# Identity times a held weight, into unread PSUM banks, in three waits of TensorE between self- and cross-attention

## The chip, the cores and the metric

The kernel runs on one core of one Trainium2 chip. The metric is the device time of one execution in microseconds (us), the median of several; lower is better. TensorE does the matrix products, VectorE (DVE) and ScalarE (ACT) read what it leaves in PSUM, GpSimd (POOL) works on SBUF, and SyncE (SP) issues nearly all transfers.

## The reference, cut to what matters

One decoder layer, post-norm, on 16 batches of 100 tokens with 256 features, all in float32:

```python
x = _layernorm(x + _L0_attn_ref(x, ...))              # windowed self-attention, 4 groups of 64
x = _layernorm(x + _L0_xattn_ref(x, ctx_1024, ...))   # cross-attention, 16 heads of 16, 361 context rows per batch
x = _layernorm(x + _L0_ffn_ref(x, ...))               # 8 experts of 688, the best 2 of each token

# in the cross-attention
Q, K, V = proj(query, wq, bq), proj(key, wk, bk), proj(value, wv, bv)
energy = einsum('bhqd,bhkd->bhqk', Q, K) / sqrt(DIM_HEAD)
out = einsum('bhqk,bhkd->bhqd', softmax(energy), V)
```

## The kernel before, in words

There are three stages that run into each other. Self-attention goes over 8 pairs of batches (`PAIRS`, loop variable `g` from 0 to 8). Cross-attention goes over 16 batches (`ITER`, loop variable `i` from -1 on) and, within one, over 16 heads `h`. The experts follow. Each engine's instructions are written out by hand in one block per engine, and they run in that order; semaphores hold an engine back until another has done its part. No planner moves anything.

The change lies where self-attention ends and cross-attention begins. At `g == PAIRS` TensorE has left of self-attention the last pair of batches (pair 7): it turns the softmax's probabilities of each half with `turn_probs(7, 0)` and `turn_probs(7, 1)` (line L1577 of the profile), then weighs the values with them in `a_weigh_values(7)` (L1587), whose result VectorE normalises in `a_normalise(7)` (L2113 to L2124). In between stand the first products of cross-attention for batch 1: `keys(1, 0)` and `keys(1, 1)` (L1662) and `queries(1)` (L1670). `turn_x1` (L1599) turns the normalised result of a pair.

The next iteration, `i == -1`, holds the scores of batch 0: `query_scores(0, h)` (L1610) leaves 100 x 361 scores in one of two banks, and VectorE takes their row maximum in `maximum` (L2167), which TensorE has to wait for before it overwrites the bank: `query_scores` of a head waits for the maximum of the head two before it (`max_ok`). VectorE also splits batch 1's keys and queries into bf16 parts there (`first_part`, `rest`, `third_part`: L2174, L2179, L2184), and SP copies the parts to the score operands `st` with six transfers for each half (`stack`, L1280). `values(0, c)` (L1684) and one constant product (L1831) are TensorE's other work in that iteration. From `i == 0` on TensorE has scores of two kinds for every head (L1610 and L1621), and the keys, queries and values of later batches besides.

PSUM is the array `ps` of 8 banks. `B_PV + 1` is bank 7 and holds the second half of the weighed values until `a_normalise` has read it (`pv_rd`). `M1` is bank 1 and holds `keys(1, 1)` until ScalarE has copied it (`k_ev`). `ident` is the 128 x 128 identity and `wv_sb` the value weights of cross-attention, which stay in SBUF throughout. A float32 product written once in the code is two matmul records with a weight load each in the trace.

Of the kernel before, what the change touches and what calls it, by code (L numbers as in the profile page):

```python
# [17 lines left out]
NB, L, D = 16, 100, 256  # L18
# [8 lines left out]
PAIRS = NB // 2  # L27
# [452 lines left out]
def wait(eng, sem, count):  # L480

    if not isinstance(count, int) or count > 0:
        eng.wait_ge(sem, count)
# [618 lines left out]
def attention(nc, until_experts, ps, ident, x, xT, wqT, wqkvT, bqk, bqkv, wop, w2T, b2, cross, cross_sources, x1d, x1Td, ctxT,  # L1102
# [3 lines left out]
    with ExitStack() as ctx:  # L1106
# [3 lines left out]
        def sem(name):  # L1110
            return ctx.enter_context(nc.semaphore(name))
# [65 lines left out]
        pT_mm, pT_ev, a_pv_mm, a_rc_ok, pv_rd = sem("pT_mm"), sem("pT_ev"), sem("a_pv_mm"), sem("a_rc_ok"), sem("pv_rd")  # L1177
# [6 lines left out]
        B_QIN, B_QK, B_V, a_B_S, B_PV = 0, 1, 3, 4, 6  # L1184
# [33 lines left out]
        wq_sb, wk_sb, wv_sb, wo_sb, ws_sb = cross.wq, cross.wk, cross.wv, cross.wo, cross.ws  # L1218
# [19 lines left out]
        M0, M1, M2, B_O, B_S, B_T = 0, 1, 2, 3, 4, 6  # L1238

        def stages(i):  # L1240

            return 0 <= i + 2 < NB, 0 <= i + 1 < NB, 0 <= i < NB, 0 <= i - 1 < NB
# [3 lines left out]
        with nc.Block() as block:  # L1246
# [269 lines left out]
            def _(pe):  # L1516
# [137 lines left out]
                def keys(b, m):  # L1654
                    if m == 0:
                        wait(pe, cx_in[b % NX], 16 * (b // NX))
                        wait(pe, x2T_ev, b - 3)
                    else:
                        wait(pe, mT_ev[0], b - 1)
                        wait(pe, lg_ev, b - 4)  # L1660
                    for k in range(KC):
                        mm = pe.matmul(ps[:, M0 + m, 0:CTX], wk_sb[:, k, m * P:(m + 1) * P], cx[b % NX][:, k, :],  # L1662
                                       start=(k == 0), stop=(k == KC - 1))
                    mm.then_inc(k_mm, 1)

                def queries(b):
                    pe.wait_ge(x1T_in[b % 2], 16 * (b // 2 + 1))
                    for m in range(KC):
                        for k in range(KC):
                            mm = pe.matmul(ps[:, M2, m * L:(m + 1) * L], wq_sb[:, k, m * P:(m + 1) * P],  # L1670
                                           x1T_sb[b % 2][:, k, :], start=(k == 0), stop=(k == KC - 1))
                    mm.then_inc(q_mm, 1)
# [42 lines left out]
                def logits(b):  # L1715
# [8 lines left out]
                                       start=(k == 0), stop=(k == KC - 1))  # L1724
                    mm.then_inc(lg_mm, 1)

                lists = ps[0:VT, B_T + 1, 0:P]
                rank = ps[0:L, B_O, 0:(GROUPS[3][1] - GROUPS[3][0]) * E]

# [2 lines left out]
                for g in range(PAIRS + 1):  # L1732
                    if g < PAIRS:
                        qk(g, 0)
                        qk(g, 1)
                        if g == 0:
                            pe.wait_ge(w_in, N_W)
                            a_values(g)
                            for k in range(KC):
                                mm = pe.matmul(ps[:, B_PV, k:k + 1], wop_sb[:, k * P:(k + 1) * P], w2_sb[:, :],  # L1740
                                               start=True, stop=True)
                            mm.then_inc(weff_mm, 1)
                            pe.wait_ge(act_set, 1)
                        learned_window(g)
                        if g > 0:
                            a_values(g)
                    if g == 1:
                        pe.wait_ge(consts, 7)
                    if g == PAIRS:
                        pe.wait_ge(k_ev, 1)  # L1750
                        keys(1, 0)
                    if 1 <= g <= PAIRS:
                        turn_probs(g - 1, 0)
                    if g == PAIRS - 1:
                        pe.wait_ge(cross_in, 16 * cross.LOADS)
                        pe.wait_ge(dx_ev, PAIRS)
                        keys(0, 0)
                    if g == PAIRS:
                        pe.wait_ge(q_ev, 1)
                        queries(1)  # L1760
                    if 1 <= g <= PAIRS:
                        turn_probs(g - 1, 1)
                    if g == PAIRS:
                        pe.wait_ge(k_ev, 2)
                        keys(1, 1)
                    if g + 1 < PAIRS:
                        q_in(g + 1)
                    if 1 <= g <= PAIRS:
                        a_weigh_values(g - 1)
                    if g < PAIRS:  # L1770
                        scores(g)
                    if g == PAIRS - 1:
                        pe.wait_ge(qk_ev, 2 * PAIRS)
                        queries(0)
                        keys(0, 1)
                    if 2 <= g <= PAIRS:
                        turn_x1(g - 2)
                for i in ITER[1:-1]:
                    kq, s, t, tail = stages(i)
                    for h in range(H):  # L1780
                        if s:
                            query_scores(i + 1, h)
                        if h == 8 and i < 0:
                            turn_x1(PAIRS - 1)
                        if t:
                            key_scores(i, h)
                        if h == 0 and kq and t:
                            keys(i + 2, 0)
                        if h == 1 and kq and t:
                            queries(i + 2)  # L1790
                        if h == 2 and tail:
                            weigh_values(i - 1, NG - 1)
                        if h == 3 and kq and t:
                            keys(i + 2, 1)
                        if h == 4 and tail:
                            turn_weighed(i - 1)
                        if h == 4 and t:
                            turn_maximum(i, 1)
                        if h == 5 and t:
                            weigh_values(i, 0)  # L1800
                        if h == 6 and tail:
                            turn_attended(i - 1)
                        if h == 7 and s:
                            values(i + 1, 0)
                        if h == 8 and tail:
                            project(i - 1)
                        if h == 9 and t:
                            weigh_values(i, 1)
                        if h == 10 and s:
                            values(i + 1, 1)  # L1810
                        if h == 11 and s:
                            values(i + 1, 2)
                        if h == 12 and 2 <= i < NB:
                            logits(i - 2)
                        if h == 12 and i in GROUP_AT:
                            R.rank_rows(pe, GROUP_AT[i], ps[0:L, M1, RK])
                        if h == 12 and i == 14:
                            R.rows_of_full(pe, ps[:, M1, GA], ps[0:1, M1, EX])
                        if h == 12 and i < NB and i - 2 in GROUP_AT:
                            R.enter_group(pe, GROUP_AT[i - 2], ps[0:VT, M1, LS])  # L1820
                        if h == 12 and i == 12:
                            R.count_full(pe, ps[0:VT, M1, CN:CN + 1])
                        if h == 12 and i == 13:
                            R.number_full(pe, ps[0:VT, M1, PS:PS + 1])
                        if h == 12 and s:
                            turn_maximum(i + 1, 0)
                        if h == 13 and i < 0:
                            pe.wait_ge(xT_ev, PAIRS)
                            pe.wait_ge(c_step, 1)
                            for k in range(KC):  # L1830
                                mm = pe.matmul(ps[0:L, B_O, 0:D], bvr[:, k, :], wo_sb[:, k, :],  # L1831
                                               start=(k == 0), stop=(k == KC - 1))
                            mm.then_inc(c_mm, 1)
                        if h == 13 and t:
                            weigh_values(i, 2)
                        if h == 14 and tail:
                            turn_x2(i - 1)
                        if h == 15 and i == NB - 1:
                            pe.wait_ge(mT_ev[1], NB)
                            X.turn_rows(pe, Step(0, 0), M2)  # L1840
# [609 lines left out]
```

## Time and profile before

| | |
|---|---|
| median of 3 runs | 665.42 us (663.97, 665.42, 665.53) |
| span of the profiled execution | 659.8 us |
| its own time beyond the span | not listed; the median lies 5.6 us above the span |
| TensorE matmul busy | 623.2 us, 94% |
| TensorE weight load busy | 531.4 us, 81% |
| VectorE busy | 375.0 us, 57% |
| ScalarE busy | 314.6 us, 48% |
| GpSimd busy | 292.8 us, 44% |
| mean granted TensorE clock | 0.978 of full speed |

The span runs from the first to the last instruction. Self-attention takes up to about 105 us of it, cross-attention to about 395 us, the experts the rest. The profile gives the TensorE clock that was granted as a share of full speed, and the idle time of an engine together with what ended it.

### The profile page before, as it was taken

The page shows a single profiled execution, that of the slowest core. Times are in us where ns is not written, and L with a number is a line of the kernel's source. Part 1 is how long each engine was busy: PE and PEld are TensorE (multiplying, and loading weights), DVE is VectorE, ACT ScalarE, POOL GpSimd, SP SyncE. Part 2 cuts the span into 40 slices and gives each one's busy share as a digit, 9 for nine tenths or more (in the row PEclk, how much of TensorE's full clock was granted, in tenths as well). Part 3 has the DMA queues.
Part 4 walks back from the last instruction along what each step waited for, and adds up shares of the span by engine and source line. Part 5 has one row for each costly group of instructions (what it writes and reads, how often), then busy time and mean ns, then how long its engine had stood idle before and what let it go on. Part 6 is the DMA issues. An engine that isn't in the chain of part 4 may idle for free.

```text
span 659.8 us, 16890 instructions
## 1 busy us (share of the span) xinstructions
PE 623.2 (94%) x5909; PEld 531.4 (81%) x5910; DVE 375.0 (57%) x997; ACT 314.6 (48%) x813; POOL 292.8 (44%) x526
## 2 busy tenths in 40 slices
PE   7999978999999998999899979999999999999994
PEld 6999955677777776777677768899999999999994
DVE  3778786777777876788677857322222222222245
ACT  2455452777777766777667675121121222112124
POOL 4345465333463349444764252424343342425244
PEclk9999995999999999999989999999999999999998
DMA  8332204565666654444343348688676777666543
GB/s 245 109 93 75 64 28 128 161 195 179 203 191 193 191 136 127 111 127 116 104 109 103 91 143 292 227 271 224 203 212 225 234 231 218 211 196 204 180 138 140
DMA packets 73298, 109.37 MB, mean 166 GB/s; under 512 B 9802, under 2 KB 50834, under 8 KB 72466
## 3 DMA queue, kind: packets, MB, share of 16 engines
q1 hardware_dynamic: 67282, 100.40, 48.9%
q0 software_dynamic: 5952, 8.14, 5.5%
q8 instruction: 38, 0.62, 0.4%
q14 instruction: 26, 0.21, 0.1%
HBM read 73.77 MB, written 12.44 MB: 131 GB/s over the span
## 4 chain that ended last, share of the span: by engine, by line
PE 82%; DVE 7%; POOL 3%; issue 3%; ACT 2%; DMA 1%; SPq 0%; POOLq 0%; DVEq 0%; ACTq 0%
PE ps L804 22%; PE ps L853 11%; PE ps L1610 6%; PE ps L1662 6%; PE ps L1684 6%; PE ps L1637 5%; PE ps L1621 5%; PE ps L1542 3%; PE ps L1705 2%; PE ps L1670 2%; PE ps L1550 2%; PE ps L1531 2%; PE ps L1587 1%; POOL r_ln L365 1%; PE ps L784 1%
## 5 line engine op out<-in xcount | busy, mean ns | idle before, releaser
L2167 DVE TENSOR_REDUCE cmx<-ps 100x1 f32<-100x361 f32 x256 | 134.6, 531 | 61.1 <-PE ps L1610 56.7
L804 PE MATMUL ps<-xsT,W 128*128 128x128 f32 x1408 | 164.5, 275 | 0.0
L804 PEld LDWEIGHTS ps<-xsT,W 128*128 128x128 f32 x1408 | 160.6, 192 | 0.3 <-issue 0.2
L1937 ACT ACTIVATE cpr<-ps 128x300 f32<-128x300 f32 x256 | 104.7, 419 | 58.6 <-PE ps L1621 58.0
L1610 PE MATMUL ps<-st 96*100 96x361 bf16 x256 | 85.7, 338 | 4.7 <-DVE cmx L2167 3.4
L1621 PEld LDWEIGHTS ps<-st 120*128 120x128 bf16 x768 | 62.6, 102 | 32.6 <-issue 9.2
L853 PE MATMUL ps<-WD,hT 128*128 x384 | 88.1, 379 | 0.5 <-issue 0.5
L1621 PE MATMUL ps<-st 120*128 120x100 bf16 x768 | 76.6, 208 | 4.3 <-ACT st L1942 2.0
L853 PEld LDWEIGHTS ps<-WD,hT 128*128 128x128 f32 x384 | 70.6, 190 | 8.9 <-issue 0.5
L1008 DVE TENSOR_SCALAR y<-ps,wt 128x256 f32<-128x256 f32 x28 | 13.6, 484 | 106.3 <-PE ps L853 106.3
L719 POOL DMA_INDIRECT accd<-y,si x28 | 44.9, 1605 | 64.6 <-DMA accd<-y,si 54.5
L885 ACT ACTIVATE sg<-ps 128x512 f32<-128x512 f32 x32 | 19.1, 596 | 95.2 <-PE ps L804 81.5
L1431 POOL COPY parts<-parts 128x722 bf16<-128x722 bf16 x32 | 27.9, 873 | 67.9 <-DVE parts L2174 67.9
L1684 PE MATMUL ps<-cwv_sb,cx 128*128 128x256 f32 x192 | 53.2, 400 | 0.0
L1610 PEld LDWEIGHTS ps<-st 96*100 96x100 bf16 x256 | 32.5, 127 | 23.8 <-DVE cmx L2167 13.8
L1662 PE MATMUL ps<-cx,cwk_sb 128*128 128x361 f32 x128 | 47.6, 495 | 0.0
L1637 PE MATMUL ps<-cpr,cva 128*32 128x100 f32 (+1 forms) x1536 | 47.0, 255 | 0.0
L700 POOL DMA_INDIRECT xs<-x2d,gi x32 | 32.7, 1023 | 25.7 <-POOL gi L697 25.7
L993 DVE TENSOR_TENSOR hT<-sg,ps 128x128 f32<-128x128 f32 x32 | 9.2, 288 | 52.8 <-ACT sg L888 52.8
L877 ACT ACTIVATE wt<-xs 128x8 f32<-128x8 f32 x32 | 6.7, 209 | 63.5 <-PE ps L784 61.9
L1637 PEld LDWEIGHTS ps<-cpr,cva 128*32 128x32 f32 (+1 forms) x1536 | 32.7, 110 | 5.1
L1684 PEld LDWEIGHTS ps<-cwv_sb,cx 128*128 128x128 f32 x192 | 33.4, 193 | 2.6
(270 smaller groups left out, 1033.8 us busy)
## 6 DMA issues: line engine op xcount, KB each, us to landing
W<-in_wgu SPq DMA_DIRECT2D x32, 1408.0 KB, 6.5
st<-parts SPq DMA_DIRECT2D x192, 115.2 KB, 2.5
WD<-in_wd SPq DMA_DIRECT2D x6, 1024.0 KB, 5.5
cx<-in_ctxT SPq DMA_DIRECT2D x16, 361.0 KB, 4.1
x_sb<-in_x SPq DMA_DIRECT2D x8, 200.0 KB
x1d<-x SPq DMA_DIRECT2D x8, 200.0 KB
x1Td<-x1T SPq DMA_DIRECT2D x8, 200.0 KB, 3.5
x1T_sb<-x1Td SPq DMA_DIRECT2D x16, 100.0 KB, 3.7
```

What stands on the lines that cost most here:

```text
L700: pool.indirect_dma_start(self.xs[:, t.slot, :], None, self.x2d[0:known, :], bass.IndirectOffsetOnAxis(ap=self.gi[:, t.slot:t.slot + 1], a ...
L719: pool.indirect_dma_start(self.accd, bass.IndirectOffsetOnAxis(ap=self.si[:, t.par:t.par + 1], axis=0), self.y[:, t.par, :], None, compute ...
L804: mm = pe.matmul(out[:, i * P:(i + 1) * P], self.columns(t, k, c), self.xsT[:, t.par, k, :], start=(k == 0), stop=(k == KC - 1))
L853: mm = pe.matmul(ps[:, bank, 0:D], hT[:, t.par, c, :], WD[:, c, bass.ds(e, 1), :], start=(c == 0), stop=(c == FC - 1))
L1431: pool.tensor_copy(parts[:, m, 0:3:2, 0:CTX], parts[:, m, 4:5, 0:CTX].to_broadcast([P, 2, CTX]))
L1610: pe.matmul(ps[0:L, B_S + h % 2, 0:CTX], st[b % NX][0:SR, h, CTX:KQ], st[b % NX][0:SR, h, 0:CTX], start=True, stop=True).then_inc(s_mm, 1)
L1621: mm = pe.matmul(ps[:, B_T + h % 2, c * L:(c + 1) * L], st[b % NX][:, h, FROM[c]:FROM[c] + P], st[b % NX][:, h, CTX:KQ], start=True, stop= ...
L1637: mm = pe.matmul(ps[j * VC:(j + 1) * VC, B_O, g * L:(g + 1) * L], va[b % 2][0:n, c, h, :], pr[0:n, h % (2 * HG), c * L:(c + 1) * L], start ...
L1662: mm = pe.matmul(ps[:, M0 + m, 0:CTX], wk_sb[:, k, m * P:(m + 1) * P], cx[b % NX][:, k, :], start=(k == 0), stop=(k == KC - 1))
L1684: mm = pe.matmul(ps[:, bank, o:o + D], cx[b % NX][:, k, FROM[c]:FROM[c] + P], wv_sb[:, k, :], start=(k == 0), stop=(k == KC - 1))
L1937: act.activation(pr[:, h % (2 * HG), :], ps[:, B_T + h % 2, 0:NCH * L], ACT.Exp).then_inc(exp_ok, 1)
L2167: dve.tensor_reduce(mx[:, half, hh:hh + 1], ps[0:L, B_S + h % 2, 0:CTX], AX_X, ALU.max).then_inc(max_ok, 1)
```

## The change

A helper `keep_warm(bank, n)` is added on TensorE. It multiplies the identity, as the stationary operand, by 256 columns of `wv_sb`, `n` times, into a bank that nobody reads before it is written again. It is called three times: 4 products after `keys(1, 0)`, 5 after `queries(1)` (both into bank 7), and 3 ahead of `query_scores(0, 2)` (into bank 1). Two waits are added ahead of them, so that what lies in the bank has been read: `pv_rd` at 14 (pair 6 normalised) and `k_ev` at 4 (all keys of batches 0 and 1 copied). No other engine's instructions change, and nothing is removed or moved.

```diff
+                def keep_warm(bank, n):
+                    for _ in range(n):
+                        pe.matmul(ps[:, bank, 0:D], ident[:, :], wv_sb[:, 0, :], start=True, stop=True)
+
                 lists = ps[0:VT, B_T + 1, 0:P]
...
                     if g == PAIRS:
                         pe.wait_ge(k_ev, 1)
                         keys(1, 0)
+                        pe.wait_ge(pv_rd, 2 * (PAIRS - 1))
+                        keep_warm(B_PV + 1, 4)
                     if 1 <= g <= PAIRS:
                         turn_probs(g - 1, 0)
...
                     if g == PAIRS:
                         pe.wait_ge(q_ev, 1)
                         queries(1)
+                        keep_warm(B_PV + 1, 5)
                     if 1 <= g <= PAIRS:
                         turn_probs(g - 1, 1)
...
                     for h in range(H):
+                        if h == 2 and i < 0:
+                            pe.wait_ge(k_ev, 4)
+                            keep_warm(M1, 3)
                         if s:
                             query_scores(i + 1, h)
```

TensorE's instructions at the end of self-attention, one row for those of one kind that follow each other, with the semaphores that the first of them waits for (`x_1`, `a_pr` and `ident` are the normalised result, the probabilities and the identity; `cwk_sb`, `cwq_sb` and `cwv_sb` the weights of cross-attention):

```order
 L1662 MATMUL ps<-cx,cwk_sb 128x361 [waits c_k_ev]
 L1662 MATMUL ps<-cx,cwk_sb 128x361
+L1729 MATMUL ps<-cwv_sb,ident 128x256 [waits pv_rd]
+L1729 MATMUL ps<-cwv_sb,ident 128x256 x3
 L1577 MATMUL ps<-ident,a_pr 100x100 [waits p_ok]
 L1577 MATMUL ps<-ident,a_pr 100x100 x3
 L1670 MATMUL ps<-x1T_sb,cwq_sb 128x100 [waits cx1T_in1,c_q_ev]
 L1670 MATMUL ps<-x1T_sb,cwq_sb 128x100 x3
+L1729 MATMUL ps<-cwv_sb,ident 128x256 x5
 L1577 MATMUL ps<-ident,a_pr 100x100 [waits p_ok]
 L1577 MATMUL ps<-ident,a_pr 100x100 x3
```

Nine products are put in front of the two groups that turn pair 7's probabilities; all the others keep their order. On the same engine, in the first heads of iteration -1 (`st` holds the score operands):

```order
 L1610 MATMUL ps<-st 100x361 [waits pT_ev,kq_in0]
 L1610 MATMUL ps<-st 100x361
+L1729 MATMUL ps<-cwv_sb,ident 128x256 [waits c_k_ev]
+L1729 MATMUL ps<-cwv_sb,ident 128x256 x2
 L1610 MATMUL ps<-st 100x361 [waits c_max_ok] x6
 L1684 MATMUL ps<-cwv_sb,cx 128x256 [waits c_k_ev]
```

Three products stand between the scores of head 1 and those of head 2, which are the first that wait for a maximum.

## Rows read from the trace of the kernel before

**Rows 1.** The page: busy time of each engine, and the clock in 40 slices.

```profile
PE 623.2 (94%) x5909; PEld 531.4 (81%) x5910; DVE 375.0 (57%) x997; ACT 314.6 (48%) x813; POOL 292.8 (44%) x526
...
PEclk9999995999999999999989999999999999999998
```

**Rows 2.** Windows: stretch, length, engines' busy us (instructions), PEclk, DMA share, GB/s.

```profile
96.00:98.00 2.00, 1.27 (x12) 1.10 (x10) 1.97 (x5) 1.52 (x3) 1.90 (x3) 1.00 0.27 93
98.00:100.00 2.00, 0.29 (x2) 0.29 (x3) 1.67 (x4) 0.88 (x3) 2.00 (x2) 0.52 0.44 116
...
114.00:116.00 2.00, 2.00 (x11) 1.72 (x10) 1.77 (x5) 0.28 (x1) 1.59 (x3) 0.71 0.41 110
```

**Rows 3.** Timeline of TensorE, 84 to 109: start, length, instruction [idle before].

```profile
84.74 0.51 PE L1577 MATMUL ps<-ident,a_pr 100*100 100x100 f32 x4
85.09 1.40 PE L1662 MATMUL ps<-cx,cwk_sb 128*128 128x361 f32 x4
86.33 0.51 PE L1577 MATMUL ps<-ident,a_pr 100*100 100x100 f32 x4
87.43 1.63 PE L1587 MATMUL ps<-a_va,prT 100*100 100x65 f32 x16 [0.59 <-ACT prT L1895]
...
95.82 0.55 PE L1577 MATMUL ps<-ident,a_pr 100*100 100x100 f32 x4 [1.99 <-ACT a_pr L1920]
96.21 1.06 PE L1670 MATMUL ps<-x1T_sb,cwq_sb 128*128 128x100 f32 x8
99.71 0.91 PE L1577 MATMUL ps<-ident,a_pr 100*100 100x100 f32 x4 [2.44 <-ACT a_pr L1920]
100.41 2.66 PE L1662 MATMUL ps<-cx,cwk_sb 128*128 128x361 f32 x4
...
106.14 0.81 PE L1610 MATMUL ps<-st 96*100 96x361 bf16 x2
108.30 0.98 PE L1610 MATMUL ps<-st 96*100 96x361 bf16 x2 [1.35 <-DVE cmx L2167]
```

**Rows 4.** Timeline of DVE and ACT, 88 to 105.

```profile
88.39 0.18 DVE L2113 RECIPROCAL a_rc<-ps 100x4 f32<-100x4 f32 x1 [2.43 <-PE ps L1587]
...
99.94 0.57 ACT L1955 ACTIVATE kf<-ps,bq 128x100 f32<-128x100 f32 x2
...
104.38 0.18 DVE L2113 RECIPROCAL a_rc<-ps 100x4 f32<-100x4 f32 x1 [4.67 <-PE ps L1587]
```

**Rows 5.** Timeline of TensorE, 112 to 117, at half and at full clock.

```profile
112.32 1.91 PE L1684 MATMUL ps<-cwv_sb,cx 128*128 128x256 f32 x4
114.03 0.51 PE L1610 MATMUL ps<-st 96*100 96x361 bf16 x1
...
115.38 1.03 PE L1684 MATMUL ps<-cwv_sb,cx 128*128 128x256 f32 x4
116.25 0.32 PE L1610 MATMUL ps<-st 96*100 96x361 bf16 x1
```

**Rows 6.** Waits of DVE (103 to 121), then timeline of SP and of weight loads.

```profile
DVE cmx L2167 <- PE ps L1610: 1.1, 4, 0.5
...
113.62 6.82 SPq L1280 DMA_DIRECT2D st<-parts  x10
...
119.90 0.12 PEld L1610 LDWEIGHTS ps<-st 96*100 96x100 bf16 x1 [0.88 <-DMA st<-parts]
```

**Rows 7.** Timeline of TensorE behind two stalls on POOL, and a window.

```profile
256.55 0.26 PE L1651 MATMUL ps<-negid,mxp 100*120 100x100 bf16 x1 [2.21 <-POOL mxp L1426]
...
260.59 0.32 PE L1610 MATMUL ps<-st 96*100 96x361 bf16 x1
...
329.67 0.26 PE L1651 MATMUL ps<-negid,mxp 100*120 100x100 bf16 x1 [2.21 <-POOL mxp L1426]
...
334.76 0.32 PE L1610 MATMUL ps<-st 96*100 96x361 bf16 x1
...
331.00:332.00 1.00, 1.00 (x17) 0.56 (x8) 0.12 (x1) 0.71 (x2) 1.00 (x3) 0.50 0.64 182
```

## The prediction

> **What bounds the kernel now.** I read the page first. TensorE is busy 94% of the span, and its clock row is full but for two places, a 5 in the seventh slice and an 8 near the middle; the 8 in the last slice is the drain [rows 1]. So TensorE sets the pace nearly everywhere, and what happens to its clock matters where it does. The windows narrow the first place down. From 96 to 98 us the clock is still 1.00; the next window reads 0.52, that is 2.4 GHz for its first 0.08 us and 1.2 GHz from then on; the window from 114 reads 0.71, full speed only in its last 0.84 us [rows 2]. The chip thus ran at 1.2 GHz from 98.1 to 115.2 us, some 17 us.
>
> What TensorE did before the fall is in its timeline [rows 3]. It waited 1.99 us for the first half of pair 7's probabilities until 95.82, had 1.4 us of light work, and waited 2.44 us for the second half until 99.71. Then comes the price. The same transposes that took 0.35 us to the next group (84.74 to 85.09) take 0.70, and the four key records, 1.24 us at full clock (85.09 to 86.33), still run at 0.6 us each. VectorE, whose next task is to normalise pair 7, sat idle 4.67 us for it, until 104.38 [rows 4]. In that stretch the chain is TensorE's, at half clock.
>
> Behind 104.38 the chain is mostly VectorE's: normalise pair 7, then a row maximum for each of 16 heads and the splitting of batch 1 between them. VectorE waited there for scores only four times, 1.1 us together, 0.5 us the longest [rows 6]. It also decides when the split parts of batch 1 can be copied: SP issues them from 113.62, and the first score product of iteration 0 waits 0.88 us for their landing, until 119.90 [rows 6]. From there on TensorE has work for two batches in every head, and its pace holds to the end. Time won ahead of 104.38 therefore goes through VectorE and the copies into TensorE's start at 119.90, and from there to the end.
>
> **The change, part by part.** Nothing goes away. Added are 4, 5 and 3 products, each two records: 8, 10 and 6.
>
> Price of a record: the trace has the same moving operand, 256 columns of `cwv_sb`, in L1684. At full clock 4 records take 0.87 us to the next instruction (115.38 to 116.25), 0.218 each; at half clock 1.71 us (112.32 to 114.03), 0.428 each [rows 5].
>
> First filler: 8 x 0.218 = 1.74 us, into the idle 1.99 us that ends at 95.82 [rows 3]. It fits, with 0.25 us left. Its new wait is for the normalising of pair 6; VectorE did that from 88.39 [rows 4], at some five operations a half, and so had read the bank before TensorE's idle time began. It costs nothing. If it were late, the transposes of pair 7 would queue behind it.
>
> Second filler: 10 x 0.218 = 2.18 us into the idle 2.44 us that ends at 99.71; 0.26 us left. Both fillers lie beside VectorE's and ScalarE's softmax of pair 7, which sets the times 95.82 and 99.71 and does not wait for them. As long as the clock is full they cost nothing, and of the 4.43 us of idle time only 0.5 remain, so I take it that the clock holds at 98.1.
>
> The Trainium skill (TensorE: Matmul & The Clock Gate, section "Back-to-back issue gap") puts a warm matmul of N columns at N/2.4 plus 2.5 ns, which for 256 columns makes 0.109 us. By that the two fillers would cover 0.87 and 1.09 us, half of the idle time, and the case for a held clock would be weaker; the float32 records measure 0.218, twice that, and the sum goes by them.
>
> What a held clock gives: from 99.71 the transposes take 0.35, the keys 1.24, and from the start of `a_weigh_values` to VectorE's reciprocal it is 88.39 - 87.43 = 0.96 us [rows 3, 4]. The sum is 2.55 us instead of 4.67: VectorE starts at 102.26 and 2.12 us are won. One thing could be late in its place, the copy of the turned probabilities: ScalarE is in the queries' copy until 99.94 + 0.57 = 100.51 and then needs some 0.5 us [rows 4], so about 101.0, while TensorE gets there at 99.71 + 0.35 + 1.24 = 101.30. It stays hidden by 0.3 us.
>
> Third filler: 6 x 0.218 = 1.31 us between the scores of heads 1 and 2. Head 2 started at 108.30 after 1.35 us of idle time [rows 3]; it waits for VectorE's first maximum, which moves with VectorE to about 106.2. TensorE, faster on its part, has done head 1 by about 104 (the copies of batch 0's parts, which the scores wait for, have been under way since before 99). The filler ends near 105.3. Its wait on `k_ev` is for a copy by ScalarE that follows the keys at 101.30, so it is over before 102.5. Cost nothing, with 0.9 us to spare. Behind it stand all later scores, and VectorE's maxima behind those.
>
> What comes then is what I know least. From 106 on TensorE has only one score product (0.15 us of streaming at full clock) for every 0.5 to 1 us of VectorE, up to the first values, and no filler. I expect the clock to fall there after all, later than before. If it stays up, VectorE may save up to the 1.1 us that it waited for scores. If it falls and comes back no earlier than now, at 115.2, then one values group that ran at full clock (115.38) starts about 2 us earlier and runs at half: 1.71 - 0.87 = 0.84 us more on TensorE, partly beside VectorE; and the same for the next at worst, in the part of it that is cold. Bounds: 1.1 us won, 1.1 lost. The nearest row is today's stretch, in which both engines wait little, so I take the middle, nothing.
>
> Sum against the profiled execution: span 659.8 - 2.1 = 657.7. The median lies 5.6 us above that span, and I carry this over: 665.4 - 2.1 = 663.3.
>
> **One thing far from the edit.** There are two stalls of 2.21 us on GpSimd, alike in all they contain, ending at 256.55 and 329.67. After the second the clock went to 0.50, after the first it did not. From the stall's end to the score product behind the next keys the first needs 260.59 - 256.55 = 4.04 us, the second 334.76 - 329.67 = 5.09 [rows 7]: a cold stretch there costs 1.05 us. So the same stall can fall on either side, and a shift by 2 us can rid the kernel of one cold stretch or give it another. The Trainium skill (TensorE: Matmul & The Clock Gate, section "What's actually happening") says that the clock's activity window runs free of the kernel's start, so that the count of cold products varies between runs of one kernel. By that rule a stall can turn cold in one run and not in the next, and the trace agrees: 0.50 behind one stall and full clock behind its twin.
>
> **The rivals.**
>
> *One cold stretch fewer.* All above, and the stall near 330 keeps its clock: 663.3 - 1.05 = 662.2. For it: only one of two is cold now. Against it: the other may turn cold in exchange, which leaves the sum. The opposite, both cold, gives 664.4.
>
> *Given back before iteration 0.* The clock falls in the sparse stretch, and the values and the constant product run cold while TensorE, not VectorE, is last: 1.1 us come back, 664.4. For it: TensorE's work is dense from the first values on. Against: the copies that land last hang on VectorE, not on the values.
>
> *Slower: the clock falls in spite of the fillers.* If identity products don't hold it and it falls at 98.1 as today, the second filler has run 0.8 us at full clock from 96.21 + 1.06 = 97.27 [rows 3], 4 records, and the other 6 take 6 x 0.428 = 2.6 us, to 100.7: 1.0 us later than 99.71. The third takes 2.6 us from 106.14 + 0.81 = 106.95 [rows 3], to 109.5, where head 2 stood at 108.30: 1.2 us more, with VectorE behind it. Together 2.2, 667.6. It decides by whether the clock falls before about 99.2: from there on what is left of the second filler fits into its 0.26 us of slack even at half clock. For it: 1.4 us of real work between the waits did not help. Against it: key products of the same kind of records keep the clock at 1.00 through 96 us.
>
> *It does nothing.* The clock is held, but the 2.1 us vanish in a wait for the copies; 665.4. Against it: SP issues those of batch 1 on VectorE's word [rows 6], and those of batch 0 are issued early.
>
> **How the numbers follow.** The forecast, 663.3, has 0.60, with its own range 662.2 to 664.3. One cold stretch fewer 0.13, given back (or one more cold stretch) 0.14, slower 0.08, nothing 0.05. A difference of 0.3% is 2.0 us, about what a measurement of this kernel can tell from no change, and the forecast lies just beyond it. Of its 0.60 I count 0.36 as faster and 0.24 as the same; with 0.13 and a little of the others, faster is 0.50; same is 0.24 + 0.13 + 0.04 = 0.41; slower 0.09. The range is 661.6 to 665.5: below, one cold stretch fewer and part of the 1.1 us; above, nothing gained. The slower case is left out.
>
> **What the profile will show.** A clock of 1.00 in the windows from 98 to 104; L1729 in three groups of 8, 10 and 6 records at 0.218 us; transposes still at about 95.8 and 99.7; VectorE's wait for L1587 down from 4.67 to about 2.6 us; copies of batch 1 from about 111.5 and the first score of iteration 0 at about 117.8. The prediction is wrong if the clock is 0.50 from 98 to 102, if transposes start after 100, or if VectorE's reciprocal is early and the score at 119.90 is not.

## The result, and the profile after

| | before | after |
|---|---|---|
| median of 9 runs each, side by side | 665.1 us (661.65 to 667.36) | 659.9 us (657.2 to 662.76) |
| ratio, with its 95% interval | | 0.9937 (0.9912 to 0.9963) |
| span of the profiled execution | 659.8 us | 660.0 us |
| that execution's own time | not listed | 661.94 us |
| mean clock of the profiled execution | 0.978 | 0.988 |

The kernel became faster, and by more than was forecast: the median lies below the predicted range. Yet the two profiles have the same span. So a whole span says little here, and the profiles have to be read by stretches.

The busy times and the 40 slices of the clock on the page of the changed kernel:

```profile
PE 627.7 (95%) x5933; PEld 536.0 (81%) x5934; DVE 373.6 (57%) x997; ACT 315.0 (48%) x813; POOL 292.9 (44%) x526
...
PEclk9999998899999998999999999999999999999998
```

The 5 of the seventh slice [rows 1] has become two 8s, and the 8 near the middle has moved from the 21st slice to the 16th. Windows of the same kernel (busy us of PE, PEld, DVE, ACT and POOL, then clock, DMA share and GB/s):

```profile
98.00:100.00 2.00, 2.00 (x13) 1.83 (x13) 1.93 (x5) 1.11 (x3) 2.00 (x2) 1.00 0.00 0
...
112.00:114.00 2.00, 1.79 (x9) 1.08 (x7) 2.00 (x6) 0.00 (x0) 1.07 (x2) 0.52 0.04 11
...
118.00:120.00 2.00, 2.00 (x10) 1.39 (x8) 1.00 (x3) 1.22 (x2) 0.00 (x0) 0.77 0.42 105
```

Where the clock had fallen before [rows 2] it is 1.00 now. It falls at about 112.1 and is back at about 118.9: 6.8 us at half clock in place of 17. The timeline of TensorE and of VectorE's first reciprocal (start, length, instruction, idle before):

```profile
95.04 1.89 PE L1729 MATMUL ps<-cwv_sb,ident 128*128 128x256 f32 x8
97.20 0.55 PE L1577 MATMUL ps<-ident,a_pr 100*100 100x100 f32 x4 [0.26 <-ACT a_pr L1930]
...
98.48 2.35 PE L1729 MATMUL ps<-cwv_sb,ident 128*128 128x256 f32 x10
101.08 0.55 PE L1577 MATMUL ps<-ident,a_pr 100*100 100x100 f32 x4 [0.26 <-ACT a_pr L1930]
101.47 1.41 PE L1662 MATMUL ps<-cx,cwk_sb 128*128 128x361 f32 x4
...
103.59 0.18 DVE L2123 RECIPROCAL a_rc<-ps 100x4 f32<-100x4 f32 x1 [2.51 <-PE ps L1587]
...
105.63 0.51 PE L1610 MATMUL ps<-st 96*100 96x361 bf16 x2 [1.02 <-DMA st<-parts]
105.98 1.46 PE L1729 MATMUL ps<-cwv_sb,ident 128*128 128x256 f32 x6
107.50 0.80 PE L1610 MATMUL ps<-st 96*100 96x361 bf16 x2
...
114.19 1.91 PE L1684 MATMUL ps<-cwv_sb,cx 128*128 128x256 f32 x4
115.90 0.51 PE L1610 MATMUL ps<-st 96*100 96x361 bf16 x1
116.20 1.91 PE L1684 MATMUL ps<-cwv_sb,cx 128*128 128x256 f32 x4
...
120.65 0.33 PE L1610 MATMUL ps<-st 96*100 96x361 bf16 x1 [0.56 <-DVE cmx L2177]
```

This execution is 1.38 us later than the old profile at pair 7's first transposes (97.20 against 95.82) for a reason at its start, so only differences count. The fillers end 0.26 us ahead of both groups of transposes, which keep their distance (3.88 us, before 3.89). From the second group to the reciprocal it is 2.51 us, before 4.67 [rows 4]. Then two groups of values run at half clock, 1.71 us each to the next instruction, where before only the first of the three did [rows 5]. From pair 7's first transposes to iteration 0's first score, the way that the sum was about, it is 120.65 - 97.20 = 23.45 us, before 119.93 - 95.82 = 24.11. Of 2.16 us won, 1.5 were given back. They went through VectorE, which waited 2.6 us for scores behind the reciprocal, before 1.1 [rows 6]; total, times and longest:

```profile
DVE cmx L2177 <- PE ps L1610: 2.6, 3, 1.2
```

### The profile page after: what moved, and what is told of

It reads as the page before. It is cut to its first block, busy times and chain, and to the rows that moved or that the text cites. A ratio compares the mean times of both kernels' runs of the same rounds, so it can differ in the third digit from the quotient of the medians.

```text
span 660.0 us, 16938 instructions
## 1 busy us (share of the span) xinstructions
PE 627.7 (95%) x5933; PEld 536.0 (81%) x5934; DVE 373.6 (57%) x997; ACT 315.0 (48%) x813; POOL 292.9 (44%) x526
## 4 chain that ended last, share of the span: by engine, by line
PE 83%; DVE 8%; POOL 3%; ACT 2%; issue 2%; DMA 1%; POOLq 0%; SPq 0%; DVEq 0%; ACTq 0%
PE ps L804 23%; PE ps L853 11%; PE ps L1610 6%; PE ps L1662 6%; PE ps L1684 6%; PE ps L1637 5%; PE ps L1621 5%; PE ps L1542 3%; PE ps L1705 2%; PE ps L1670 2%; PE ps L1531 2%; PE ps L1550 2%; PE ps L1587 1%; POOL r_ln L365 1%; DVE cmx L2177 1%
## 5 line engine op out<-in xcount | busy, mean ns | idle before, releaser
L1610 PEld LDWEIGHTS ps<-st 96*100 96x100 bf16 x256 | 32.4, 127 | 24.1 <-DVE cmx L2177 11.1
```

Source lines behind the costliest of these rows:

```text
L1610: pe.matmul(ps[0:L, B_S + h % 2, 0:CTX], st[b % NX][0:SR, h, CTX:KQ], st[b % NX][0:SR, h, 0:CTX], start=True, stop=True).then_inc(s_mm, 1)
```

## The experiments

Each ratio is to the kernel before on the same chip; `A`, `B` and `C` are the first, second and third filler.

| run | what | median us | ratio (95%) | mean clock of its runs | first transposes to score at i = 0, us |
|---|---|---|---|---|---|
| e1 | A and B | 661.27 | 0.9963 (0.9943 to 0.9982) | 0.984 | 22.25 |
| e2 | C | 662.0 | 0.998 (0.9963 to 0.9997) | 0.981 | 24.51 |
| e3 | A | 661.46 | 0.9984 (0.9964 to 1.0005) | 0.982 | 23.19 |
| e8 | B | 662.15 | 0.9961 (0.9943 to 0.998) | 0.985 | 22.32 |
| e4 | before | 662.77 | 1.001 (0.9986 to 1.0034) | 0.978 | 24.10 |
| e5 | full change | 659.63 | 0.9948 (0.9925 to 0.9971) | 0.990 | 22.21 |
| e6 | full, sparse stretch filled | 659.66 | 0.9938 (0.9914 to 0.9961) | 0.991 | 22.03 |
| e7 | as e6, and both stalls | 657.44 | 0.9911 (0.989 to 0.9931) | 0.993 | 22.04 |
| e12 | before, both stalls | 660.17 | 0.9964 (0.9942 to 0.9985) | 0.982 | 24.10 |
| e16 | full, fillers doubled | 661.64 | 0.9983 (0.9961 to 1.0006) | 0.991 | 23.69 |

The medians of the kernel before beside them were 662.75 (e1 to e4), 663.82 (e5 to e8), 662.53 (e12) and 663.08 us (e16). The last column is of one profile each.

**The parts of the change.**

e1 is the changed kernel without C:

```diff
-                        if h == 2 and i < 0:
-                            pe.wait_ge(k_ev, 4)
-                            keep_warm(M1, 3)
```

e2 is the changed kernel without A and B:

```diff
                         keys(1, 0)
-                        pe.wait_ge(pv_rd, 2 * (PAIRS - 1))
-                        keep_warm(B_PV + 1, 4)
...
                         queries(1)
-                        keep_warm(B_PV + 1, 5)
```

e3 leaves out both B and C. e8 leaves out A and C, and has the wait for the bank ahead of B:

```diff
                         queries(1)
+                        pe.wait_ge(pv_rd, 2 * (PAIRS - 1))
                         keep_warm(B_PV + 1, 5)
```

> Only the first two fillers (4 and 5 products ahead of the two groups of transposes), without the third. Theory 1: what counts is the clock between 98 and 104 us, which these two hold, so the ratio to the kernel before stays at that of the full change, 0.992 to 0.996, with a clock of 1.00 from 98 to 104. Theory 2: the third filler carries the clock through the sparse stretch up to the first values and is worth a good part, so the ratio is 0.996 to 0.999 here and the clock falls nearer to 105 than to 112.

> Only the first filler (4 products). Theory 1a, both waits have to be filled: the 2.44 us of idle time ahead of 99.7 is still there, the clock falls between 98 and 102 in most executions and VectorE waits over 4 us for the weighed values; ratio 0.999 to 1.001. Theory 1b, one filled wait of the two is enough to hold the clock: VectorE's wait is about 2.6 us and the ratio is 0.993 to 0.997, as with both.

> Only the second filler (5 products ahead of pair 7's second transposes, with the wait for the bank). With the first alone the clock fell three microseconds later than before and the ratio was 0.998. Theory 1: the second alone fills the wait next to the fall, and the keys and weighed values then run at full clock in some executions only; ratio 0.997 to 0.999. Theory 2: the light stretch ahead of it, with 2 us idle, is enough for the clock to fall near 98, the 10 records take up to 4.3 us and end after the probabilities are ready; ratio 1.000 to 1.003.

> Only the third filler (3 products between the scores of heads 1 and 2). Theory 1: the clock has fallen at about 98 as in the kernel before, the filler runs at half clock (6 x 0.428 = 2.6 us, more than the 1.35 us of idle time there), so the ratio is 1.000 to 1.003. Theory 2: its activity brings the clock back some microseconds before the 115 us of the kernel before, and the ratio is 0.997 to 0.999.

With A and B the clock was full to 109.7 us, and the way 22.25 us. The clock is as theory 1 has it; the ratio, 0.9963, lies at the border between the two. With A alone VectorE's wait tells that the clock was held for longer but not long enough:

```profile
100.98 0.55 PE L1577 MATMUL ps<-ident,a_pr 100*100 100x100 f32 x4 [2.44 <-ACT a_pr L1926]
101.37 2.07 PE L1662 MATMUL ps<-cx,cwk_sb 128*128 128x361 f32 x4
103.23 2.82 PE L1587 MATMUL ps<-a_va,prT 100*100 100x65 f32 x16
...
104.75 0.18 DVE L2119 RECIPROCAL a_rc<-ps 100x4 f32<-100x4 f32 x1 [3.77 <-PE ps L1587]
```

The transposes and the first keys run at full clock, the weighed values (2.82 us for 16 records) at half. Its wait, 3.77 us, lies between both theories. B alone did all that A and B did in its profile (2.50 us from transposes to reciprocal), and its ratio is theirs, better than either theory allowed. So, as far as one profile each can show it, the wait next to the fall is the one to fill, though 1.99 us of idle time stand open ahead of it; the intervals of A alone and B alone overlap. C alone does nothing for that: 4.39 us from transposes to reciprocal, and the way was 24.51. Its clock had fallen early, at 94.4, and come back at 101.2, before C began at 102.89, so C ran at full clock and not at half as theory 1 had it, and it did not bring the clock back as theory 2 had it. Its ratio lies in the range of theory 2, but the interval reaches 0.9997, a tie with the kernel before for practical purposes. With C the clock fell 14.7 to 15.0 us after pair 7's first transposes (the five profiles of the full change), without it 12.0 and 12.1 us (e1, e8). The way is no shorter for that, and the intervals of e1, e8 and the full change overlap, so no run shows that C is worth anything.

**The full change and the kernel before, five profiles each.** e4, e9, e10 and e11 are the kernel before, e5, e13, e14 and e15 the changed one, all without an edit.

> The kernel before, once more, for a second profile and its runs' clocks. Theory 1: the first profile of before was one of its fastest executions, because the cold stretch behind 98 us is longer in most others, or further stretches are cold; this profile then has a span of 661 to 665 us, a mean clock under 0.978, and ratio 1.000. Theory 2: the cold stretches are as in the first profile (17 us, about 3.4 us near 330, 3.4 us near 16) and the spans differ for another cause, such as transfers.

> The full change once more, beside the kernel before on the same chip. Theory 1: the change is worth what the held clock gives on average, about 0.26 us for each microsecond less at half clock; with a mean clock of 0.989 against 0.979 for before, that is some 13 us less at half clock and 3.4 us, ratio 0.994 to 0.996. Theory 2: the fillers give the 2.1 us of the sum and what lay beyond it in the first comparison was scatter; ratio 0.9965 to 0.998, no better than with the first two fillers alone (0.9963).

> The kernel before, one profile more, for the spread of its cold stretches. Both profiles so far need 24.1 us from pair 7's first transposes to iteration 0's first score and 539.3 to 539.9 us from there to the end. Theory 1: this one is colder in one of the two (over 24.6, or over 540.3) as chance has it, since the mean of its runs is 2 us above those two. Theory 2: both are as before, and the spread lies ahead of pair 7 (its first transposes anywhere from 93.5 to 98.1 us).

> As the last, a further profile of the kernel before; the same two theories, the same numbers.

> As the last, a further profile of the kernel before; the same two theories, the same numbers.

> The full change, a further profile. Theory 1: the way from pair 7's first transposes to iteration 0's first score is 22.2 to 23.5 us again, 1.5 to 2.5 us shorter than in the five profiles of before, and the stretch behind it is 539.3 or 540.5 us, by the number of stalls on GpSimd that end cold, as in the kernel before. Theory 2: the stretch behind is always at its lower value, so that the change gives another 0.7 us there. Theory 3: the start is what differs, and the first transposes come before 95.4 us, the mean of the kernel before.

> As the last, a further profile of the full change; the same theories, the same numbers.

> As the last, a further profile of the full change; the same theories, the same numbers.

| us | before (first, e4, e9, e10, e11) | mean | after (first, e5, e13, e14, e15) | mean |
|---|---|---|---|---|
| start to first transposes of pair 7 | 95.8, 95.3, 94.9, 95.2, 95.7 | 95.4 | 97.2, 96.6, 95.6, 97.2, 94.1 | 96.1 |
| to first score of i = 0 | 24.11, 24.10, 24.96, 25.02, 24.98 | 24.63 | 23.45, 22.21, 22.17, 23.49, 22.23 | 22.71 |
| to the end | 539.9, 539.3, 540.3, 540.5, 540.2 | 540.0 | 539.4, 539.3, 539.2, 539.3, 539.2 | 539.3 |
| span | 659.8, 658.7, 660.1, 660.7, 660.9 | 660.0 | 660.0, 658.1, 657.0, 660.0, 655.5 | 658.1 |

The way of the change has two values in either kernel, and the values groups tell them apart. e10, the kernel before with the longer way:

```profile
111.67 1.91 PE L1684 MATMUL ps<-cwv_sb,cx 128*128 128x256 f32 x4
114.95 1.91 PE L1684 MATMUL ps<-cwv_sb,cx 128*128 128x256 f32 x4
116.96 1.15 PE L1684 MATMUL ps<-cwv_sb,cx 128*128 128x256 f32 x4
```

The first two groups and part of the third run at half clock (2.01 us from 114.95 to 116.96 with a score product between; in the first profile 1.02), and the way takes 25.0 us instead of 24.1. In the first profile of the changed kernel, and in e14, it was the second and the third group. The changed kernel with the shorter way, e15:

```profile
108.11 1.14 PE L1684 MATMUL ps<-cwv_sb,cx 128*128 128x256 f32 x4
...
111.10 1.63 PE L1684 MATMUL ps<-cwv_sb,cx 128*128 128x256 f32 x4
...
112.73 1.03 PE L1684 MATMUL ps<-cwv_sb,cx 128*128 128x256 f32 x4
```

Both kinds follow the clock. In the kernel before it fell at 98.1 and 97.5 and was back at 115.1 and 114.6 in the two shorter ones; in e9 to e11 it fell at 96.3 to 97.2, was back at 103.2 to 104.0, fell again at 106.6 to 107.5 and was back only at 116.8 to 117.7. With the change it fell once, at 108.9 to 112.1, for 3.4 us in the three shorter ones and 6.8 in the two longer. VectorE's waits for scores on the way go with it: 1.1 us in the shorter and 2.1 to 2.2 in the longer ones of before, 1.2 to 1.3 and 2.6 to 2.7 with the change. So e4 went as its theory 2 said and e9 to e11 as theory 1.

On average the way is 1.92 us shorter. The stretch behind it is 0.7 us shorter too: three of five profiles of before have both stalls' products cold, none of the change's five has more than one. That this belongs to the change is not borne out by the other profiles with fillers ahead of iteration 0 and none in the stalls: e1, e2, e3, e6, e8 and e16 need 540.7, 540.4, 539.7, 540.7, 541.0 and 540.2 us there, about 540.5 on average, with both stalls cold in e2 and e16 and one cold for 6.8 us instead of 3.4 in e1, e6 and e8. With the change's five they come to 539.9, and the kernel before has 540.0. The start, of which the last section tells, happened to be 0.7 us longer in the change's five profiles. The timed runs differ by more, 3.5 to 4.2 us by the two ratios. The sum of the two stretches, 2.7 us or 0.996, lies inside both intervals; the way alone, 1.9 us or 0.9971, lies at the upper end of e5's and outside the first.

**More fillers.**

```diff
 # e6
+                        if h in (4, 5, 6) and i < 0:
+                            keep_warm(M1, 2 if h == 6 else 1)
 # e7: also; e12: this alone, in the kernel before
+                        if h == 12 and i in (7, 11):
+                            pe.wait_ge(wo_rd, i)
+                            keep_warm(M0, 4)
                         if h == 12 and s:
                             turn_maximum(i + 1, 0)
```

> The full change plus four further products (one ahead of the scores of heads 4 and 5 each, two ahead of those of head 6, iteration -1), 8 records of 0.218 us in idle times of 0.2 to 1.0 us. Theory: the clock fell near 112 us because TensorE had little to do from 107 on, and the two later groups of values then ran at half clock, 2 x 0.84 us. With the stretch filled the clock stays at 1.00 up to 120 us, the way from pair 7's first transposes to iteration 0's first score goes from 23.4 us to 21.5 to 22.2, and the ratio is 0.002 under that of the full change. Rival: VectorE and the copies set that way, and it stays above 22.2 and the ratio the same; or the fillers are late and hold scores up, and it is 0.001 above.

> As the last, and besides 4 products into bank 0 ahead of the product that waits 2.21 us on GpSimd near 255 and 328 us. Theory: 8 x 0.218 = 1.74 us fit into each stall, the clock holds behind both, and about one cold stretch of 1.05 us for each run goes away: 0.001 to 0.0015 under the ratio of the run with the sparse stretch filled. Rival: the stall's end is set by GpSimd, and whatever keeps the clock is hidden; ratio the same.

> The kernel before with only the 4 products ahead of each of the two products that wait 2.21 us on GpSimd, none between self- and cross-attention. Theory 1: the stalls' cold stretches add about 1.05 us for one or both in most executions of any of these kernels, and filling them is worth 0.9975 to 0.999 by itself, with the stretch behind iteration 0's first score at 538.1 us in the profile as in the run with all filled. Theory 2: what made that run 2 us faster than the full change was chance or the sparse stretch; ratio 0.9995 to 1.001.

With the sparse stretch filled the clock was 1.00 from 111 to 120 us, all values ran at 1.03 us a group, and the way was 22.03 us, the shortest. That is 0.2 us under the shorter ways of the full change and 1.4 under its longer ones. The ratio is 0.001 lower, which the intervals don't resolve. The stalls did more. Timeline of TensorE at the first stall of e7, and the clock row of its page:

```profile
251.69 1.97 PE L1729 MATMUL ps<-cwv_sb,ident 128*128 128x256 f32 x8
254.04 0.26 PE L1651 MATMUL ps<-negid,mxp 100*120 100x100 bf16 x1 [0.39 <-POOL mxp L1426]
...
PEclk9999999999999999999999999999999999999998
```

The 2.21 us of idle time [rows 7] are down to 0.39, the clock row has no dent up to the drain, and from iteration 0's first score to the end it is 538.1 us: 1.2 less than with one cold stretch in the change's profiles, 2.4 less than with two in e10 (540.5). In the kernel before the same two fillers gave 538.6 us and a ratio of 0.9964 by themselves, a little more than the theory had allowed; the profiles of before, 540.0 on average, account for 1.4 of its 2.4 us. e7 is the best version, 0.9911; its interval ends at 0.9931, below the 0.9948 of the full change, though the two intervals overlap.

**Twice the fillers.**

```diff
-                        keep_warm(B_PV + 1, 4)
+                        keep_warm(B_PV + 1, 8)
...
-                        keep_warm(B_PV + 1, 5)
+                        keep_warm(B_PV + 1, 10)
...
-                            keep_warm(M1, 3)
+                            keep_warm(M1, 6)
```

> The full change with 8, 10 and 6 products instead of 4, 5 and 3. Theory 1: the fillers were free because they ended some 0.25 us ahead of the probabilities; doubled, the first overhangs by 8 x 0.218 - 0.25 = 1.5 us and the second starts that late and overhangs by 10 x 0.218 - 0.26 = 1.9 more, so pair 7's second transposes and VectorE's reciprocal come 3.4 us later than with the full change, and the ratio is 0.999 to 1.001 instead of 0.995. Theory 2: there is slack elsewhere that takes it up, and the ratio stays under 0.997.

```profile
93.12 3.62 PE L1729 MATMUL ps<-cwv_sb,ident 128*128 128x256 f32 x16
96.57 0.51 PE L1577 MATMUL ps<-ident,a_pr 100*100 100x100 f32 x4
...
97.81 4.51 PE L1729 MATMUL ps<-cwv_sb,ident 128*128 128x256 f32 x20
102.16 0.51 PE L1577 MATMUL ps<-ident,a_pr 100*100 100x100 f32 x4
...
104.62 0.18 DVE L2123 RECIPROCAL a_rc<-ps 100x4 f32<-100x4 f32 x1 [5.46 <-PE ps L1587]
```

The transposes have no idle time ahead of them any more: they wait for the fillers. From the first filler's start to the reciprocal it is 11.50 us, with the full change 103.59 - 95.04 = 8.55, so 2.95 us later where 3.4 were expected. The ratio rises from 0.9948 to 0.9983, some 2.3 us, between the ranges of the two theories. The table's 23.69 us count from transposes that are late themselves; from the first filler's start it is 27.14 us to iteration 0's first score, with the full change 24.4 in the shorter and 25.6 in the longer profiles. So they lose 2.8 us against the shorter ones and only 1.5 against the longer ones, where values ran cold: in this profile the clock was 1.00 from the first filler past iteration 0's first score, and all values ran at full clock.

## Why the prediction was wrong, by its steps

**What held.** The clock is 1.00 from 98 to 104; the groups of 8 and 10 records end 0.26 us ahead of the transposes, as 0.218 us a record had it; VectorE's wait is 2.51 us where 2.55 stood, and the first term of the sum, 2.12 us, measures 2.16. That the clock falls after all in the sparse stretch was expected too, and came between 108.9 and 112.1 us in all five profiles of the changed kernel. That fillers which overhang cost time is shown by their doubling.

**The third filler's margin.** It was to have 0.9 us to spare, as head 1 would be done by about 104. TensorE, faster now, had to wait for the copies of batch 0's parts: 1.02 us in the first profile, 0.53 to 1.05 in the others. Head 1 was done at about 106, 104.6 by the old profile's times, and of the margin 0 to 0.56 us was left. It cost nothing even so: head 2 started 3.91 us after VectorE's reciprocal with the third filler (107.50 - 103.59) and without it (e1, 108.02 - 104.11).

**The term of the sparse stretch and the values, put at nothing between 1.1 won and 1.1 lost.** Against the one profile of before at hand it was 0.2 to 0.3 us lost in three profiles and 1.5 in two, more than the bound: two groups of values ran cold, not one and a part, and VectorE waited for their scores. But the kernel before does the same: three further profiles of five take 0.9 us more than the one that I read. I took its 24.11 us for the kernel, while the mean is 24.63. Averaged over both kernels the term comes out at 2.16 - 1.92 = 0.24 us lost.

**The stalls far from the edit, put at nothing in the sum.** The rival "one cold stretch fewer" had the price of a cold stretch right (1.05 us; the stretch to the end steps by about 1.1), but as it was written, with no stall cold, it came in no profile of the change: each has one cold, like the profile that I read. Two were cold in three further profiles of before. The 0.7 us between the two means may be chance, and by the profiles of e1, e2, e3, e6, e8 and e16 it most likely is.

**The base: the step that failed.** The sum had two parts, a span of 659.8 - 2.1 = 657.7 us and the 5.6 us that I carried over from span to median. The first came out: the changed kernel's span is 658.1 us on average in the five profiles and 658.3 in the nine timed runs. The second did not. In the runs that list both, an execution's own time is about 2.0 us above its own span (1.9 with the changed kernel). So the 5.6 us were 2.0 us that every execution has and some 3.6 us by which the median execution of before was longer than the profiled one. I let these 3.6 us stand after the change as if they were a constant, and they were not there: 657.7 + 1.9 = 659.6, and 659.9 was measured. The same distance, from the span of the first profile to the median, was 5.6 us before and is -0.1 us after (from 660.0 to 659.9). The profiled execution was not a picture of the median one, and one execution was no ground for a term of that size. It was not odd among profiles, though: its start (95.8 us, mean 95.4) and its span (659.8, mean 660.0) are near those of the five; only its way between the stages was short.

**What stays open.** Why the timed executions of before are longer than its profiles. The forecast was 2.1 us, and the profiles show 1.9 between the stages. The ratios say 4.2 (2.5 to 5.9 by its interval) and 3.5 us (1.9 to 5.0). The changed kernel's timed runs have mean spans of 658.3 and 658.0 us, as its profiles (658.1). The kernel before has 660.0 in its five profiles, but 660.8 and 661.7 in its timed runs on the chips of e1 and e5, and in the first comparison its median was 665.1 where it was 662.5 to 663.8 later. So the rest lies in executions of before of which there is no trace. More time at half clock is not what they list: their mean granted clock is 0.979 and 0.978, that of the five profiles 0.977. Whether it is the start, where the row shows no measured clock, or something else can't be told. Of the 3.4 us by which the forecast missed, the step is known, but not the cause.

## What to carry to other kernels

Where an engine idles for microseconds in front of a stretch that its clock decides, work without a reader can be free and still make the kernel faster: what it must not do is end after what it waits beside, and a timeline shows that margin to 0.1 us. Look for every such stall, not only the longest chain: filling the two stalls of 2.2 us in the middle (0.9964 alone) was worth as much as the first two fillers between the stages (0.9963). And before a difference of 0.3% is worked out on a profile, compare that execution's own time with the median, and take several profiles: here two profiles of equal span stood for programs that differ by 0.6%. What lies between one profile's span and the median is no constant of the kernel: only the 2 us that every execution has beyond its own span may be carried over.

## What the runs showed of the hardware

The clock changed at moments that one program does not fix. In five profiles of before it fell at 96.3 to 98.1 us; in three of them it came back near 103.6 and fell again near 107, and in two it stayed down up to about 115, with the same work in the same order.

At the very start products ran at half rate with the clock row at 1.00. In the first profile of the change the first 16 records of L1542 took 4.90 us, with 1.00 in the window; in e15 they took 2.94. The window and the timeline row of the change, then the row of e15:

```profile
9.00:11.00 2.00, 1.89 (x6) 1.92 (x7) 0.00 (x0) 0.36 (x1) 0.26 (x1) 1.00 0.97 358
...
9.12 4.90 PE L1542 MATMUL ps<-qinT,wqkv_sb 128*128 128x200 f32 x16 [0.69 <-ACT qinT L1894]
```

```profile
7.74 2.94 PE L1542 MATMUL ps<-qinT,wqkv_sb 128*128 128x200 f32 x16 [0.69 <-ACT qinT L1894]
```

The trace explains the 1.00: its first clock record comes at 13.1 us in the profile of the change and at 6.5 us in e15, and ahead of that record the row shows nothing that was measured. The products tell the clock there. These 2 us, together with the moment at which the first operands land (4.4 to 6.0 us), shift pair 7's first transposes between 93.5 and 98.1 us over all profiles, though nothing ahead of them was changed. Leaving out the doubled fillers, the seven profiles in which these transposes come at 96.6 us or later have their first clock record at 12.4 to 14.4 us, the ten in which they come earlier at 4.5 to 8.8 us. The Trainium skill (TensorE: Matmul & The Clock Gate, section "What's actually happening") says that the number of cold products at a kernel's start varies from run to run, and the traces agree.
